# Eight PSUM banks for the first pair's projections, an attention copy split over two engines, and a reordered tail in an attention + mixture-of-experts layer

## What was changed

- The projections of the first pair go round all eight PSUM banks; those of later pairs keep banks 6 and 7.
- At a chunk's start the projection parts of iterations 2, 3 and 4 are all issued in iteration 2, ahead of that chunk's first AV.
- VectorE copies AV bank 4, ScalarE copies bank 5 (behind the exponent of iteration 1 of the next chunk), each with a semaphore.
- In the normalisation stage ScalarE copies the transposed block first in each turn.
- GpSimd waits only for the last AV before it issues the first shared gate and up weights; the first down weights wait for the last `attnT` as before.
- In the tail `yg` has four buffers, and the last three shared weight loads come after gathers 3, 5 and 7, not all after gather 1. The roots of the final layernorm are taken in batches of 4, 4, 4, 2, 2 and no `finish` stands in the unit before the last.

```diff
 def parts_before(i):
+    if i % KT in (3, 4):
+        i += 5 - i % KT
     return min(len(PARTS), i * len(PARTS) // (QCN * KT - 10))
...
+    def proj_bank(n):
+        return pb[n % 8] if n < NG else pb[6 + n % 2]
...
             if part == 0:
-                if n >= 2:
+                if n >= 8 and hp == 0:
+                    t.wait_ge(proj_copied, n - 7)
+                elif hp > 0:
                     t.wait_ge(proj_copied, n - 1)
...
+            if it % KT == 2:
+                next_projections()
             if it >= 2:
...
                 if ka == 0 and ia > 0:
-                    t.wait_ge(avs_set, 2 * (ia // KT))
+                    t.wait_ge(avs0_set, ia // KT)
                 t.matmul(pb[4][:], V_p[:, pa, ka, 0:128], es[:, ia % ESN, 0:512],
                          start=(ka == 0), stop=(ka == KT - 1))
+                if ka == 0 and ia > 0:
+                    t.wait_ge(avs1_set, ia // KT)
                 t.matmul(pb[5][:], V_p[:, pa, ka, 64:192], es[:, ia % ESN, 512:1024],
                          start=(ka == 0), stop=(ka == KT - 1)).then_inc(av_done, 1)
...
+            if it % KT != 2:
+                next_projections()
...
-            v.tensor_copy(out=avs[:, 0, :], in_=pb[4][:]).then_inc(avs_set, 1)
-            v.tensor_copy(out=avs[:, 1, :], in_=pb[5][:]).then_inc(avs_set, 1)
+            v.tensor_copy(out=avs[:, 0, :], in_=pb[4][:]).then_inc(avs0_set, 1)
...
+        def evict_attention(n):
+            s.wait_ge(av_done, KT * (n + 1))
+            if n > 0:
+                s.wait_ge(attn_set, 2 * n)
+            s.copy(out=avs[:, 1, :], in_=pb[5][:]).then_inc(avs1_set, 1)
...
+            if it % KT == 1 and it >= KT:
+                evict_attention(it // KT - 1)
...
         for i in range(NT + 3):
+            if i >= 3:
+                evict_x1T(i - 3)
             if i < NT:
...
-            if i >= 3:
-                evict_x1T(i - 3)
...
+        def roots(a, b):
+            s.wait_ge(fst_set, b)
+            s.activation(out=lnv[:, a:b], in_=mv[:, a:b, 1], func=AF.Ln, bias=eps_s[:]).then_inc(fln_set, 1)
+            s.activation(out=nmean[:, a:b], in_=mv[:, a:b, 0], func=AF.Copy, scale=-1.0).then_inc(fln_set, 1)
+            s.wait_ge(fln_set, fln_count[b] - 1)
+            s.activation(out=rstd[:, a:b], in_=lnv[:, a:b], func=AF.Exp, scale=-0.5).then_inc(frs_set, 1)
...
+            for i in range(a, b):
+                s.activation(out=shift[:, i:i + 1], in_=nmean[:, i:i + 1], func=AF.Copy,
+                             scale=rstd[:, i:i + 1]).then_inc(shift_set, 1)
...
-        for u in range(UA, SH_UNITS):
-            for fsub in range(4):
-                shared_silu_step(u * 4 + fsub)
-                if u >= SH_UNITS - 2 and fsub > 0:
-                    finish((u - SH_UNITS + 2) * 4 + fsub - 1)
-                if u == SH_UNITS - 1 and fsub == 0:
-                    finish(3)
-        for i in range(7, NT):
-            finish(i)
+        for i in range(SA, (SH_UNITS - 1) * 4):
+            shared_silu_step(i)
+        shared_silu_step((SH_UNITS - 1) * 4)
+        roots(0, 4)
+        shared_silu_step((SH_UNITS - 1) * 4 + 1)
+        finish(0)
+        shared_silu_step((SH_UNITS - 1) * 4 + 2)
+        finish(1)
+        finish(2)
+        shared_silu_step((SH_UNITS - 1) * 4 + 3)
+        finish(3)
+        for a, b in ((4, 8), (8, 12), (12, 14), (14, 16)):
+            roots(a, b)
+            for i in range(a, b):
+                finish(i)
...
-        g.wait_ge(attn_set, 2 * PAIRS * QCN)
+        g.wait_ge(av_done, ITER)
         for fq in range(FA):
...
+            if fq == 0:
+                g.wait_ge(attn_set, 2 * PAIRS * QCN)
             g.dma_start(out=wd[par][:], in_=sdt[:, 4 * fq:4 * fq + 4, :]).then_inc(wd_in[par], 16)
...
         for i in range(NT):
-            if i >= 2:
-                g.wait_ge(f_set, 2 * (i - 1))
+            if i >= 4:
+                g.wait_ge(f_set, 2 * (i - 3))
             for k in range(2):
-                g.indirect_dma_start(out=yg[:, i % 2, k, :], out_offset=None, in_=ybuf,
-                                     in_offset=bass.IndirectOffsetOnAxis(slot_i[:, k, i:i + 1], 0)).then_inc(yg_in[i % 2], 16)
-            if i == 1:
+                g.indirect_dma_start(out=yg[i % 4][k], out_offset=None, in_=ybuf,
+                                     in_offset=bass.IndirectOffsetOnAxis(slot_i[:, k, i:i + 1], 0)).then_inc(yg_in[i % 4], 16)
+            if i == 3:
                 g.dma_start(out=wg2[1][:], in_=sgt[:, :, (FA + 1) * 512:]).then_inc(wg2_in[1], 16)
+            if i == 5:
                 g.dma_start(out=wu2[1][:], in_=sut[:, :, (FA + 1) * 512:]).then_inc(wu2_in[1], 16)
+            if i == 7:
                 g.dma_start(out=wd2[1][:], in_=sdt[:, 4 * (FA + 1):, :]).then_inc(wd2_in[1], 16)
```

More of the change, by code:

```diff
@@ L201, in build_nc @@
     nc.sbuf_base = r0
-    yg = al("yg", [128, 2, 2, D], F32)
+    yg01 = al("yg01", [128, 2, 2, D], F32)
     assert nc.sbuf_base <= y0
+    nc.sbuf_base = spare[3]
+    yg2 = [al("yg20", [128, D], F32)]
+    nc.sbuf_base = slot_base[0] + 8192
+    yg2.append(al("yg21", [128, D], F32))
+    nc.sbuf_base = slot_base[7] + 8192
+    yg3 = [al("yg30", [128, D], F32), bob_s]
+    yg = [[yg01[:, 0, k, :] for k in range(2)], [yg01[:, 1, k, :] for k in range(2)],
+          [b[:] for b in yg2], [b[:] for b in yg3]]
     nc.sbuf_base = b0
+    K_p = al("K_p", [128, 2, N], BF16)
     avs = al("avs", [128, 2, QW], F32)
     rcp = al("rcp", [128, QW], F32)
-    K_p = al("K_p", [128, 2, N], BF16)
     V_p = al("V_p", [128, 2, KT, 192], BF16)
@@ L234, in build_nc @@
     s_done, exp_done, av_done = sem("s_done"), sem("exp_done"), sem("av_done")
-    avs_set, rcp_set, attn_set = sem("avs_set"), sem("rcp_set"), sem("attn_set")
+    avs0_set, avs1_set, rcp_set, attn_set = sem("avs0_set"), sem("avs1_set"), sem("rcp_set"), sem("attn_set")
     x1d_out = [sem("x1d_out0"), sem("x1d_out1")]
@@ L253, in build_nc @@
     pin_step = sem("pin_step")
-    yg_in = [sem(f"yg_in{i}") for i in range(2)]
+    yg_in = [sem(f"yg_in{i}") for i in range(4)]
     x1td_out = sem("x1td_out")
@@ L259, in build_nc @@
         sem("f_set"), sem("fst_set"), sem("fbn_set"), sem("fln_set"), sem("frs_set"), sem("fo_set"))
+    shift_set = sem("shift_set")
     store_out = [sem(f"store_out{i}") for i in range(2)]
@@ L283, in project @@
             n = hp * NG + j
-            bank = pb[6 + n % 2]
+            bank = proj_bank(n)
             if part == 0:
-                if n >= 2:
+                if n >= 8 and hp == 0:
+                    t.wait_ge(proj_copied, n - 7)
+                elif hp > 0:
                     t.wait_ge(proj_copied, n - 1)
@@ L320, in tensor_program, with next_projections @@
                              start=True, stop=True).then_inc(s_done, 1)
+            def next_projections():
+                if it < ITER and hp + 1 < PAIRS:
+                    i = it % (QCN * KT)
+                    if i == 0:
+                        t.wait_ge(wqkv_in[(hp + 1) % 2], 16 * ((hp + 1) // 2 + 1))
+                    for j, part in PARTS[parts_before(i):parts_before(i + 1)]:
+                        project(hp + 1, j, part)
+            if it % KT == 2:
+                next_projections()
             if it >= 2:
@@ L353, in tensor_program @@
                 if j == 0:
-                    t.wait_ge(avs_set, 2 * PAIRS * QCN)
+                    t.wait_ge(avs0_set, PAIRS * QCN)
+                    t.wait_ge(avs1_set, PAIRS * QCN)
                 t.wait_ge(x1b_set, j + 1)
@@ L556, in scale_attention @@
             if p == 0:
-                v.wait_ge(avs_set, 2 * n + 2)
+                v.wait_ge(avs0_set, n + 1)
+            if p == 4:
+                v.wait_ge(avs1_set, n + 1)
             v.reciprocal(out=rcp[64 * h2:64 * h2 + 64, cs], in_=avs[64 - 64 * h2:128 - 64 * h2, h2, cs]).then_inc(rcp_set, 1)
@@ L820, in combine @@
         def combine(i):
-            v.wait_ge(yg_in[i % 2], 32 * (i // 2 + 1))
+            v.wait_ge(yg_in[i % 4], 32 * (i // 4 + 1))
             v.wait_ge(o_added, (UA - TCN + i // 4 + (TCN + 1 if i % 4 == 3 else 1)) * 8)
-            v.scalar_tensor_tensor(out=acc[:, i, :], in0=yg[:, i % 2, 0, :], scalar=vecs[:, 9, i:i + 1],
+            v.scalar_tensor_tensor(out=acc[:, i, :], in0=yg[i % 4][0], scalar=vecs[:, 9, i:i + 1],
                                    in1=acc[:, i, :], op0=ALU.mult, op1=ALU.add).then_inc(f_set, 1)
             v.wait_ge(f_set, 2 * i + 1)
-            v.scalar_tensor_tensor(out=acc[:, i, :], in0=yg[:, i % 2, 1, :], scalar=vecs[:, 10, i:i + 1],
+            v.scalar_tensor_tensor(out=acc[:, i, :], in0=yg[i % 4][1], scalar=vecs[:, 10, i:i + 1],
                                    in1=acc[:, i, :], op0=ALU.mult, op1=ALU.add).then_inc(f_set, 1)
@@ L874, in scalar_program @@
                          bias=nm_s[:, hp % 2:hp % 2 + 1]).then_inc(exp_done, 1)
+            if it % KT == 1 and it >= KT:
+                evict_attention(it // KT - 1)
```

(23 more changed lines are left out.)

## What the kernel has to compute

```python
x = layernorm(x + attention(x))        # 16 heads of 64, softmax(q k^T / 8) v, then Wo
logits = x @ router_w.T                # 7 routed experts
top_vals, top_idx = top_k(softmax(logits), 2); top_vals /= top_vals.sum() + 1e-9
shared = (silu(x @ sg.T) * (x @ su.T)) @ sd.T          # DFF 4096
routed = sum_e combine[:, e] * expert_e(x)             # each of the same form as shared
x = layernorm(x + shared + routed)
```

## Where the time went without the edit

| | |
|---|---|
| time, median of 3 | 4033.68 us (4030.53 to 4268.4) |
| time of the profiled execution | 4029.31 us |
| its span, slowest core | 4027.7 us (cores 4000.3 to 4027.7) |
| TensorE busy | 3785.7 us (94%) |
| ScalarE busy | 1499.6 us (37%) |
| VectorE busy | 1235.6 us (31%) |
| GpSimd busy | 568.2 us (14%) |
| chain that ended last | TensorE 78%, DMA 7%, ScalarE 5% |

### One profiled run, no edit

The page is one execution under the profiler, slowest core; times in us unless marked ns, Lnnn a source line. Parts: engine busy times, 40 slices in busy tenths (PEclk is TensorE's granted clock), DMA queues, the critical chain, the costliest instruction groups (busy, mean ns, idle before and its releaser), DMA issues.

```text
span 4027.7 us, 65188 instructions; the slowest of 8 cores (4000.3 to 4027.7 us)
## 1 busy us (share of the span) xinstructions
PE 3785.7 (94%) x24647; PEld 2177.0 (54%) x25026; DVE 1235.6 (31%) x1829; ACT 1499.6 (37%) x1724; POOL 568.2 (14%) x634
## 2 busy tenths in 40 slices
PE   6999999999998886999999999999999999999977
PEld 3333333333322432444677777777777777777633
DVE  3444344344435632344211111111111111111165
ACT  2899899889898300111011111111111111111105
POOL 1000000000013003000111211112111122111120
PEclk9999999999999997999999999999999999999998
DMA  9999999997067875995789889798897987977862
GB/s 159 111 114 112 112 110 108 111 108 79 1 131 87 151 98 68 124 125 112 216 298 276 293 265 290 266 280 294 258 311 252 281 292 267 306 252 272 234 178 84
DMA packets 105867, 753.91 MB, mean 187 GB/s; under 512 B 19120, under 2 KB 39632, under 8 KB 59600
## 3 DMA queue, kind: packets, MB, share of 16 engines
q0 software_dynamic: 89744, 705.11, 77.5%
q1 hardware_dynamic: 15824, 44.62, 3.0%
HBM read 1069.78 MB, written 183.02 MB: 311 GB/s over the span
## 4 chain that ended last, share of the span: by engine, by line
PE 78%; DMA 7%; ACT 5%; issue 4%; DVE 3%; another core or an unknown queue 2%; POOL 1%; DVEq 0%; ACTq 0%; SPq 0%; POOLq 0%
PE pb L478 28%; PE pb L456 14%; PE ps L318 7%; PE pb L327 6%; PE pb L329 5%; ACT es L873 4%; PE pb L418 4%; PE pb L300 4%; PE pb L391 3%; PE pb L396 3%; PE pb L296 3%; DMA ring<-wbf,widx 3%; DMA wu<-sut 1%; DMA x1d<-x1b 1%
## 5 line engine op out<-in xcount | busy, mean ns | idle before, releaser
L478 PE MATMUL pb<-xgT,ring 128*128 128x256 bf16 x11264 | 1287.0, 273 | 11.2 <-DMA ring<-wbf,widx 7.7
L478 PEld LDWEIGHTS pb<-xgT,ring 128*128 128x128 bf16 x11264 | 1100.6, 98 | 210.5 <-issue 15.2
L873 ACT ACTIVATE es<-ps,nm_s 128x1024 bf16<-128x1024 f32 x1024 | 1095.4, 1123 | 112.6 <-PE ps L318 103.5
L928 ACT ACTIVATE s1r<-pb 128x512 bf16<-128x512 f32 x352 | 210.1, 597 | 1587.5 <-PE pb L478 1484.8
L813 DVE TENSOR_TENSOR hr<-s1r,pb 128x512 bf16<-128x512 bf16 x352 | 242.2, 688 | 1528.8 <-PE pb L478 1483.8
L456 PE MATMUL pb<-ring,hr 128*128 128x512 bf16 x2640 | 627.1, 379 | 9.2
L1061 POOL DMA_INDIRECT ring<-wbf,widx x286 | 269.9, 944 | 1254.0 <-PE pb L456 1143.0
L318 PE MATMUL ps<-q_p,K_p 64*128 64x512 bf16 x2048 | 400.5, 386 | 19.8 <-ACT es L873 5.9
L456 PEld LDWEIGHTS pb<-ring,hr 128*128 128x128 bf16 x2816 | 275.6, 98 | 257.3
L329 PE MATMUL pb<-es,V_p 128*128 128x512 bf16 x995 | 377.8, 380 | 22.3 <-issue 8.4
L327 PE MATMUL pb<-es,V_p 128*128 128x512 bf16 x925 | 360.8, 390 | 25.7 <-DVE avs L551 25.2
(11 more groups left out here) (151 smaller groups left out, 1885.2 us busy)
## 6 DMA issues: line engine op xcount, KB each, us to landing
wbf<-wtab POOLq DMA_DIRECT2D x91, 1536.0 KB, 42.5
ybuf<-ystage SPq DMA_DIRECT2D x44, 512.0 KB
xT<-xt_in POOLq DMA_DIRECT2D x8, 1024.0 KB, 36.8
acc<-xq POOLq DMA_DIRECT2D x16, 512.0 KB, 11.5
wg<-sgt POOLq DMA_DIRECT2D x8, 1024.0 KB, 22.6
wu<-sut POOLq DMA_DIRECT2D x8, 1024.0 KB, 47.1
wd<-sdt POOLq DMA_DIRECT2D x8, 1024.0 KB, 50.2
out<-outb SPq DMA_DIRECT2D x16, 512.0 KB, 2.7
```

What stands on the lines that cost most here:

```text
L478: mm = t.matmul(pb[2 * part + s % 2][:, fb * 256:(fb + 1) * 256], ring[ring_slot(k)][:, w0:w0 + 128], xgT[:, tl % 2, kc, :], start=(kc == ...
L873: s.activation(out=es[:, it % ESN, :], in_=ps[it % 2][:], func=AF.Exp, scale=0.125, bias=nm_s[:, hp % 2:hp % 2 + 1]).then_inc(exp_done, 1)
```

## On the chip

The kernel now needs 1.7% less time.

The kernel after took 3976.9 us in the median of its 9 runs against 4032.1 us in the median of 10 runs of before. Runs in which the cores of one die were held at a lower clock are left out of the comparison; of the others the ratio is 0.9828, with a 95% interval from 0.9785 to 0.987. On 4032.1 us that ratio is 69 us less (52 to 87), or 3963 us. The profiled execution took 3969.89 us, its slowest core 3968.3 us (cores 3911.4 to 3968.3).

The account below looks back on a forecast made before the run. TensorE was taken to bound nearly the whole kernel, so only its idle time could be won. The terms 18 + 3 + 18 + 22 = 61 us took 4033.7 to 3973 us, 1.5% faster, with 3945 to 4000 expected.

Parts of the forecast that it names:

- Attention: At attention's chunk boundaries, copies on two engines and projection parts ahead of the AV win 18 of 33 us.
- First projections: In the first pair, waits on VectorE's copies go, but the last x chunk lands barely before use: 3 us.
- Early weight loads: Up to the routed tiles, first gate and up loads start about 43 us earlier; with ScalarE's new order 18 us.
- Tail: In the tail, VectorE's 13.67 us gather wait, table loads and smaller stalls at unit ends go: 22 us.
- The way to the other side: Gains swallowed: attention ScalarE-bound, GpSimd's wait moved to the slot list, weights late for last four units; near 4035 us.

## Afterwards

### Why the prediction came out right, and where its terms were off

The forecast was 3973 us, 61 us less than before. Measured were 3976.9 us in the median, and 69 us less (52 to 87) by the ratio of the two kernels. The stages gained 72.8 us in the mean of the cores. The 4 us between forecast and median say less than the terms do: by the ratio the kernel after takes 3963 us, and the three larger terms were all too small, by 1.3 to 7.4 us.

**The main cause.** TensorE bounded the kernel, and the gain is idle time of TensorE that was taken away in three places: 25.4 us in attention, 19.3 us between attention and the routed tiles, 26.1 us in the tail. Idle time makes 66.3 of the 72.8 us; the rest is mostly matmuls of the tail that no longer run at the lower clock behind a wait. Attention without the projection parts in front of a chunk's first AV (the product with V) took 13.0 us more; the first shared weights issued late again cost 16.9 us; the three weight loads in front of the tail's gathers again cost 12.8 us, and the roots of the layernorm taken tile by tile again 7.4 us.

**Attention, forecast 18 us, measured 25.4.** The step counted the waits for the AV copies (33 us) and took off 15 us for ScalarE, which was to become the limit through its copy, in the last pair and in the iterations without parts. For the last pair that was right: 4.8 us of its waits went, ScalarE was busy all the time, and 0.8 us were gained. For the other seven pairs the deduction was mis-sized: of their 28.1 us of waits 24.6 us were gained. TensorE's waits for ScalarE's exponents and copy in attention came to 6.4 + 2.6 + 0.7 = 9.7 us after, against 5.9 + 6.2 = 12.1 us for its exponents before. ScalarE makes its copy (194.83 to 195.41 us at one boundary) while TensorE works off the parts (194.87 to 195.75). The copy on ScalarE was also not the part that mattered: with both copies back on VectorE attention took 1189.3 us, against 1187.1 with the split and 1212.5 before; the split alone, without the parts in front, gave 1200.1.

**First projections, forecast 3 us, measured 0.5.** The waits for VectorE went as forecast, 11.2 to 2.7 us, and the step had said that x lands only a little before it is used. It still took too little off: 6.4 us of the 8.5 came back as waits for chunks of x. The first chunk also landed 0.9 us later in this execution (20.9 against 20.0 us, means of 8 cores). In five more kernels with the eight banks the stage took 72.5 to 74.1 us, against 73.7 us before, so half a microsecond is no more than the noise of the loads. That the eight banks have any effect on the time was not shown, and they were not tried alone.

**Early weight loads, forecast 18 us together with ScalarE's new order, measured 19.3.** The mechanism was right: the first gate and up loads went into nearly idle queues (busy shares of 0.07 and 0.15 there before) and were out of the way of the last stores of x1, and the landing of the last of these stores releases the second set. From the issue of that store to the second set it was 39.0 us before and 20.6 us after; the store itself was issued only 3.3 us earlier. The second set was issued 21.8 us and the third 21.0 us earlier, counted from the first output projection matmul. With only the wait for the last `attnT` put back in front of the first loads, the 39.0 us were 40.1 us, the two sets went 20 and 18 us later again, and the wait of TensorE for the second set, gone on all 8 cores, returned on all 8. With ScalarE's order in the normalisation stage put back, that stage took 3.0 us more and the second set went 1.7 us later.

**Tail, forecast 22 us, measured 26.1.** The place of the last three weight loads behind the gathers is 12.8 us of it, and the roots in batches, with the outputs they release, are 7.4 us. The step priced the first by the 13.67 us of one core; on the 8 cores before, that wait was 13.67 to 19.85 us. The table loads stretched a step to 5.68 us, against 3.45 us of TensorE's two matmul groups, which for four steps would be 9 us; 7.4 us were measured. Of these 4.9 us are one stop of TensorE in front of its last down matmuls, which all 8 cores had before, none has after and all 8 have with tile-by-tile roots; the other 2.5 us are in slower matmuls. The Trainium skill's page "ScalarE: Activation LUTs", section "What ACT_TABLE_LOAD costs", gives about 1283 ns for a load and about 1380 ns more for a drain at each switch. The trace agrees on the load (1.28 us in each row) and shows no drain beside it: with the tile-by-tile roots put back, a load at 3939.44 us stands 0.02 us behind the end of a silu (3938.82 + 0.60). Here the measured 1.28 us decide. The remaining 5.9 us (26.1 - 12.8 - 7.4) were not isolated; the four buffers and the joint effect of the two parts are in it.

**The way to the other side** was that ScalarE would bound attention, that GpSimd's wait would only move to the slot list, and that the late loads would miss the last units. Of these, two were partly so. ScalarE does bound the last pair, which kept some 4 of its 4.8 us of waits from being gained. And on all 8 cores TensorE still stands 12 to 44 us in its longer waits around the slot list and the third set of weights, as it did before. It stands there some 20 us earlier than before, and so the gain was kept.

### What to carry to other kernels

Where one engine issues all transfers in order, look at the first wait in its sequence: 43 us of waiting in front of weights that needed only free memory cost TensorE nothing there and some 17 us later on, because the late loads were under way together with the stores that the next set of weights waited for. A pipeline's boundary is covered best by other work of the bounding engine placed in front of the wait; here that alone gave 23 of 25 us, while a second engine for the copies gave 12 alone and 2 on top. Where another engine is already the limit, as ScalarE was in the last pair, removing the wait gives little: 0.8 us of 4.8. And more gather buffers did nothing for a gather that stood behind 3 MB of weights in the same queue; its place in the queue did.

### What was not expected of the hardware

During the slot list's 32 small scatters TensorE and VectorE came to a stop on several cores, with no row that holds them. TensorE after, core 6, from the timeline:

```profile
1469.72 0.38 PE L421 MATMUL pb<-x1T,wu 128*128 128x512 bf16 x1 [0.82 <-issue]
1471.13 0.38 PE L421 MATMUL pb<-x1T,wu 128*128 128x512 bf16 x1 [1.03 <-issue]
1498.83 3.57 PE L416 MATMUL pb<-x1T,wg 128*128 128x512 bf16 x8 [27.32 <-DVE hbuf L795]
```

Single matmuls come 1.4 us apart, and then nothing for 27.32 us; VectorE of that core stands for 26.7 us up to 1498.0. The scatters were issued from 1451.29 to 1491.86; the third set of weights was issued at 1496.23, just ahead of the restart. Before, core 4 stood for 22.18 us up to 1553.20, while its DMA engines moved 12 GB/s in the mean of 1500 to 1560 us and the granted clock was 0.74. It is in both kernels, after on four of the eight cores. Whether the scatters cause it was not tried; it is a place where 20 us may still lie.
